# Node degrees of a graph layer: counting in the sorted edge list, in the layer's loop, in place of all-ones matmuls

## What was changed

Counts no longer come from PE. Edges are sorted, so a node's row end is the number of edges whose destination is at most that node. In the first 200 entries of the loop's main part, now a loop with 8 entries in its body, DVE handles one block of 128 nodes per 4 entries, one node per partition: it counts the chunks that begin at or before the node, POOL gathers that chunk's 512 destinations (4 KB per partition), and DVE counts in them. The remaining entries run in nine loops with 4 entries in the body, and between them stand one-off steps: row ends are transposed, written to DRAM and read back shifted by one, degrees are the difference, and the factors (1/deg, log, its inverse, and the root for the GCN layer) are made and stored there. `phase_n1` loads four factor rows in place of three and has no preparation of its own. The one-hot matrix is now made in one DVE instruction in place of two. The layer's semaphores are cleared and given back at its end.

```diff
+NEST = 25
+GAPS = 8
+
+
+def gap(g):
+    return 8 + 8 * NEST + 16 * g
+
+
+def pipeline_with(eng, T, stages, each, between):
+
+    U, D, o = 4, 8, bass.OrderedEngineSet([eng.engine])
+    for i in range(D):
+        for lag, f in stages:
+            if i >= lag:
+                f(Entry(i // U * U, i % U - lag))
+    with eng.bass.Fori(D, D + 8 * NEST, 8, engines=o) as i:
+        for k in range(8):
+            for lag, f in stages:
+                f(Entry(i, k - lag))
+            if each is not None and k % 4 == 3:
+                each((i - D) // 8 * 2 + k // 4, k // 4)
+    a = gap(0)
+    for g in range(GAPS + 1):
+        if g in between:
+            between[g]()
+        if g == GAPS:
+            break
+        with eng.bass.Fori(a, a + 16, U, engines=o) as i:
+            for k in range(U):
+                for lag, f in stages:
+                    f(Entry(i, k - lag))
+        a += 16
...
+            def row_ends():
+                e.wait_ge(s_rq, 1)
+                e.dma_start(RPD[1:NP + 1].rearrange("(b n) -> b n", n=128), rpt[:, 0, :]).then_inc(l_rp, 16)
+                e.dma_start(RPD[0:1].rearrange("(a n) -> a n", a=1), iotaW[0:1, 0:1]).then_inc(l_rp, 16)
+                e.wait_ge(l_rp, 32)
+                e.dma_start(rpt[:, 1, :], RPD[0:NP].rearrange("(b n) -> b n", n=128)).then_inc(l_rp, 16)
+
+            def factors():
+                e.wait_ge(s_nm, 1)
+                e.dma_start(DQ.rearrange("q (b n) -> b q n", n=128), nm[:, 0:4, :]).then_inc(l_dq, 16)
+
+            pipeline_with(e, T, [(0, loads)], None, {3: row_ends, 7: factors})
+            e.wait_ge(l_dq, 16)
...
+            def chunks(b, u):
+                wait(e, s_ix, b + 1)
+                e.sem_inc(s_pool, 1)
+                e.indirect_dma_start(LR[:, u, :], None, VL[0:EP, :].rearrange("(c x) k -> c (x k)", x=CH),
+                                     bass.IndirectOffsetOnAxis(ap=ix[:, u:u + 1], axis=0)).then_inc(l_lr[u], 16)
+
+            pipeline_with(e, T, [(0, gather)], chunks, {})
...
-                e.tensor_scalar(iob[:, q, :], iotaW[:, :], baseF[:, ds(j.at(), 1)], None, ALU.add).then_inc(s_iob, 1)
...
-                wait(e, s_iob, j.at(1))
-                e.tensor_tensor(oh[:, k, :, :], iob[:, q:q + 1, :].to_broadcast([128, 4, W]),
-                                meta[:, k, 4:8].unsqueeze(2).to_broadcast([128, 4, W]),
-                                ALU.is_equal).then_inc(s_d1, 1)
+                e.scalar_tensor_tensor(oh[:, k, :, :], iotaW[:, :].unsqueeze(1).to_broadcast([128, 4, W]),
+                                       baseF[:, ds(j.at(), 1)],
+                                       meta[:, k, 4:8].unsqueeze(2).to_broadcast([128, 4, W]),
+                                       ALU.add, ALU.is_equal).then_inc(s_d1, 1)
...
-                d4(j, S1v, 3, 0, s_p2, s_d4a, keep(e, regs, j, base_of(e, tb, j)))
+                d4(j, S1v, 2, 0, s_p2, s_d4a, keep(e, regs, j, base_of(e, tb, j)))
...
+            def chunk_of_node(b, u):
+                e.tensor_scalar(fit[:, 0:NCH], ob[:, 1, :], nval[:, ds(b, 1)], None, ALU.is_le, ALU.add,
+                                accum_out=cq[:, u, 0:1]).then_inc(s_cn, 1)
+                wait(e, s_cn, 2 * b + 1)
+                e.tensor_scalar(cq[:, u, 1:2], cq[:, u, 0:1], -1.0, 0.0, ALU.add, ALU.max).then_inc(s_cn, 1)
+                wait(e, s_cn, 2 * b + 2)
+                e.tensor_copy(ix[:, u:u + 1], cq[:, u, 1:2]).then_inc(s_ix, 1)
+
+            def row_end(b, u):
+                wait(e, l_lr[u], 16 * (b // 2 + 1))
+                e.tensor_scalar(fit[:, :], LR[:, u, 0:2 * CH:2], lim[:, ds(b, 1)], None, ALU.is_lt, ALU.add,
+                                accum_out=cs[:, u:u + 1]).then_inc(s_re, 1)
+                wait(e, s_re, b + 1)
+                e.scalar_tensor_tensor(rpf[:, ds(b, 1)], cq[:, u, 1:2], float(CH), cs[:, u:u + 1],
+                                       ALU.mult, ALU.add).then_inc(s_rf, 1)
+                chunk_of_node(b + 2, u)
+
+            def degrees():
+                e.wait_ge(l_rp, 48)
+                ch(e.tensor_tensor(nt[:, 0, :], rpt[:, 0, :], rpt[:, 1, :], ALU.subtract))
+                ch.sync()
+                ch(e.tensor_scalar(nt[:, 1, :], nt[:, 0, :], 1.0, None, ALU.max))
+                ch(e.tensor_scalar(nt[:, 2, :], nt[:, 0, :], 1.0, None, ALU.add))
+                ch(e.tensor_scalar(nm[:, 3, :], nt[:, 0, :], 1.0, None, ALU.min))
+                ch.raises(s_dg)
+                ch(e.reciprocal(nm[:, 0, :], nt[:, 1, :]))
+                ch.sync()
+
+            def scales():
+                e.wait_ge(s_lg, 2)
+                ch(e.tensor_scalar(nm[:, 1, :], nt[:, 3, :], 1.0 / 2.5, None, ALU.mult))
+                ch(e.tensor_scalar(nt[:, 1, :], nt[:, 3, :], EPS, 1.0 / 2.5, ALU.max, ALU.mult))
+                ch(e.reciprocal(nm[:, 4, :], nt[:, 2, :]))
+                ch.sync()
+                ch(e.reciprocal(nt[:, 3, :], nt[:, 1, :]))
+                ch.sync()
+                ch(e.tensor_tensor(nm[:, 2, :], nm[:, 3, :], nt[:, 3, :], ALU.mult))
+                ch.raises(s_nm)
+
+            ch = Chain(e, s_v)
+            ch(e.tensor_scalar(lim[:, :], nval[:, 0:NB], 1.0, float(NB), ALU.add, ALU.mult))
+            ch.sync()
+            chunk_of_node(0, 0)
+            chunk_of_node(1, 1)
+            pipeline_with(e, T, [(7, d4b), (2, d2), (0, d1), (3, last), (4, d4a), (4, d3)], row_end,
+                          {4: degrees, 6: scales})
...
-                wait(e, s_d1, j.at(1))
                 if not j.first(2):
                     wait(e, s_p2, j.at(-1))
-                e.copy(ohb[:, q, :, :], oh[:, j.slot(4), :, :])
...
+            def logs():
+                e.wait_ge(s_dg, 1)
+                e.activation(nt[:, 3, :], nt[:, 2, :], ACT.Ln).then_inc(s_lg, 1)
+                e.wait_ge(s_lg, 1)
+                e.activation(nt[:, 2, :], nt[:, 2, :], ACT.Sqrt).then_inc(s_lg, 1)
+
+            def turned():
+                e.wait_ge(s_rt, 1)
+                e.copy(rpt[:, 0, :], BK[0][0:NB, 0:128]).then_inc(s_rq, 1)
+
+            def roots():
+                e.wait_ge(s_tq, 1)
+                e.copy(dinv[:, :], BK[0][:, 0:NB]).then_inc(s_dv, 1)
+
+            pipeline_with(e, T, [(5, a2), (1, masks), (2, a1)], None, {1: turned, 5: logs, 7: roots})
...
-                for a in range(3):
+                for a in range(2):
                     for s in range(4):
-                        lhs = EE[:, q, a, s * 128:(s + 1) * 128] if a < 2 else onesb[:, :]
-                        rhs = oh[:, k, s, :] if a < 2 else ohb[:, q, s, :]
-                        mm = e.matmul(S1[:, a * W:(a + 1) * W], lhs, rhs, start=(s == 0), stop=(s == 3))
+                        mm = e.matmul(S1[:, a * W:(a + 1) * W], EE[:, q, a, s * 128:(s + 1) * 128], oh[:, k, s, :],
+                                      start=(s == 0), stop=(s == 3))
...
+            def turn():
+                e.wait_ge(s_rf, NB)
+                e.wait_ge(s_a2, gap(1) - 5)
+                e.transpose(BK[0][0:NB, 0:128], rpf[:, :], ident[:, :]).then_inc(s_rt, 1)
+                e.wait_ge(s_rq, 1)
+
+            def turn_roots():
+                e.wait_ge(s_nm, 1)
+                e.wait_ge(s_a2, gap(7) - 5)
+                e.transpose(BK[0][:, 0:NB], nm[:, 4, :], ident[0:NB, 0:NB]).then_inc(s_tq, 1)
+                e.wait_ge(s_dv, 1)
+
+            pipeline_with(e, T, [(5, p3), (1, p1), (6, p4), (3, p2)], None, {1: turn, 7: turn_roots})
+    recycle(nc, used)
...
-        dq = sbt(ph, "dq", [128, 3, 3, 512])
-        nm = sbt(ph, "nm", [NB, 4, 128])
-        nt = sbt(ph, "nt", [NB, 4, 128])
+        dq = sbt(ph, "dq", [128, 3, 4, 512])
...
-            e.dma_start(DEG.rearrange("(a n) -> a n", a=1), acc[0:1, 2, :]).then_inc(s_dg, 16)
-            e.wait_ge(s_dg, 16)
-            e.dma_start(nt[:, 0, :], DEG.rearrange("(b n) -> b n", n=128)).then_inc(s_dg, 16)
...
-            e.wait_ge(s_dg, 32)
-            ch(e.tensor_scalar(nt[:, 1, :], nt[:, 0, :], 1.0, None, ALU.max))
-            ch(e.tensor_scalar(nt[:, 2, :], nt[:, 0, :], 1.0, None, ALU.add))
-            ch.raises(s_d1)
-            ch(e.reciprocal(nm[:, 0, :], nt[:, 1, :]))
...
-            ch(e.tensor_tensor_scan(inc[:, :], ones[0:NB, :], nt[:, 0, :], 0.0, ALU.mult, ALU.add))
...
-                ch(e.scalar_tensor_tensor(std[:, q, 0:n], acc[:, 2, c], 1.0, std[:, q, 0:n], ALU.min, ALU.mult))
+                ch(e.tensor_tensor(std[:, q, 0:n], dq[:, g % 3, 3, 0:n], std[:, q, 0:n], ALU.mult))
...
-            e.activation(nt[:, 3, :], nt[:, 2, :], ACT.Ln).then_inc(s_lg, 1)
-            e.wait_ge(s_lg, 1)
-            e.activation(nt[:, 2, :], nt[:, 2, :], ACT.Sqrt).then_inc(s_lg, 1)
```

More of the change, by code:

```diff
@@ L78, in pipeline @@
                 f(Entry(T, k - lag))
+NEST = 25
[25 more added lines that the diff above has]
+        a += 16
+    with eng.bass.Fori(a, T, U, engines=o) as i:
+        for k in range(U):
+            for lag, f in stages:
+                f(Entry(i, k - lag))
```

(94 more changed lines are left out.)

## The computation

```python
e = relu(concat([x[src], x[dst], edge_feat]) @ W_pre + b_pre)   # 206250 x 128
deg = segment_sum(ones, dst)
safe = maximum(deg, 1.0)
s = segment_sum(e, dst); mean = s / safe
var = relu(segment_sum(e * e, dst) / safe - mean * mean)
std = sqrt(var + EPS)
mx, mn = segment_max(e, dst), segment_min(e, dst)      # mean, mx, mn, std are 0 where deg == 0
agg = concat([mean, mx, mn, std])
logd = log(deg + 1.0)
amp = agg * (logd / 2.5)
att = agg * where(deg > 0, 2.5 / maximum(logd, EPS), 0.0)
h = relu(concat([x, agg, amp, att]) @ W_post1 + b_post1) @ W_post2 + b_post2 + x
x = layernorm(x + h)
# the later GCN layer divides by the root of its own degree, deg + 1 with the self loop,
# and finds a node's edges by row pointers, the running sum of deg
```

## The kernel as it stood

| | before |
|---|---|
| median of 3 runs | 7982.96 us |
| profiled execution, its time | 7992.71 us |
| profiled execution, its span | 7990.9 us |
| mean granted clock of PE | 0.784 |
| PE (matmul) busy | 5916.4 us, 74% |
| DVE busy | 4756.0 us, 60% |
| ACT busy | 2607.5 us, 33% |
| POOL busy | 3984.2 us, 50% |

### Its profile

One profiled execution on the slowest core, in us unless ns is written; L12 is line 12 of the kernel. 1 busy time (PEld: TensorE's weight loads), 2 busy tenths in 40 slices (PEclk: granted clock), 3 DMA queues, 4 the chain that ended last, 5 costly groups with the idle time before them and its releaser, 6 DMA issues. The chain is left out here.

```text
span 7990.9 us, 162918 instructions
## 1 busy us (share of the span) xinstructions
PE 5916.4 (74%) x37690; PEld 5063.6 (63%) x37690; DVE 4756.0 (60%) x13486; ACT 2607.5 (33%) x5785; POOL 3984.2 (50%) x4134
## 2 busy tenths in 40 slices
PE   5888888888888888856666665666767677776774
PEld 4888888888888887445555553455555555555554
DVE  4666666666666666743444445555555556555557
ACT  1333333333333333111111124333333333333335
POOL 3555545555555553066666633555555555555552
PEclk7999999999999999967777776666666666666666
DMA  5444444444444443311111111111111111111111
GB/s 133 111 111 109 111 108 111 110 109 110 110 111 109 111 111 95 91 47 43 43 43 43 42 32 37 37 37 39 37 39 37 38 37 39 37 38 37 37 38 43
DMA packets 618895, 551.80 MB, mean 69 GB/s; under 512 B 315487, under 2 KB 493864, under 8 KB 618511
## 3 DMA queue, kind: packets, MB, share of 16 engines
q0 software_dynamic: 131232, 271.53, 13.8%
q1 hardware_dynamic: 362264, 163.91, 8.9%
q10 hardware_dynamic: 125272, 115.10, 5.6%
HBM read 527.69 MB, written 22.31 MB: 69 GB/s over the span
## 5 line engine op out<-in xcount | busy, mean ns | idle before, releaser
L1674 POOL DMA_INDIRECT Gt<-TAB,metat x1632 | 1588.8, 974 | 1518.7 <-DMA ad<-ADT 700.3
L520 POOL DMA_INDIRECT G<-Atab,meta x1616 | 1529.1, 946 | 1524.6 <-DVE EE L555 822.5
L1166 POOL DMA_INDIRECT Gc<-XS,metac x832 | 801.9, 964 | 533.1 <-issue 297.5
L659 PE MATMUL S<-oh,EE 128*128 128x64 f32 x6464 | 822.0, 279 | 214.9 <-issue 132.5
L659 PEld LDWEIGHTS S<-oh,EE 128*128 128x128 f32 x6464 | 775.9, 195 | 280.9 <-issue 161.7
L624 ACT COPY BS<-BK 128x512 f32<-128x512 f32 x404 | 236.9, 586 | 1850.8 <-PE BK L669 1668.5
L680 PE MATMUL S<-ohl,BS 128*128 128x64 f32 x6464 | 785.5, 275 | 6.6 <-issue 4.4
L680 PEld LDWEIGHTS S<-ohl,BS 128*128 128x128 f32 x6464 | 776.6, 196 | 12.6 <-issue 11.2
L1869 PE MATMUL SR<-P,Gt 128*128 128x128 f32 x3264 | 738.6, 397 | 0.0
L555 DVE TENSOR_TENSOR EE<-Z,G 128x512 f32<-128x512 f32 x404 | 279.3, 691 | 771.2 <-remote 736.6
L1869 PEld LDWEIGHTS SR<-P,Gt 128*128 128x128 f32 x3264 | 629.5, 288 | 112.0 <-issue 112.0
(11 more groups left out here) (269 smaller groups left out, 11410.6 us busy)
## 6 DMA issues: line engine op xcount, KB each, us to landing
mm<-MM ACTq DMA_DIRECT2D x404, 256.0 KB
ZR<-in_eft SPq DMA_DIRECT2D x404, 128.0 KB
dstb<-in_lin SPq DMA_DIRECT2D x404, 128.0 KB
Gt<-TAB,metat POOLq DMA_INDIRECT x1632
G<-Atab,meta POOLq DMA_INDIRECT x1616
Gc<-XS,metac POOLq DMA_INDIRECT x832
ad<-ADT SPq DMA_DIRECT2D x816, 0.2 KB
WB<-Btab SPq DMA_DIRECT2D x404, 32.0 KB
```

What stands on the lines that cost most here:

```text
L520: e.indirect_dma_start(G[:, k, s, :], None, Atab, bass.IndirectOffsetOnAxis(ap=meta[:, k, s:s + 1], axis=0)).then_inc(l_g[k], 16)
L659: mm = e.matmul(S1[:, a * W:(a + 1) * W], lhs, rhs, start=(s == 0), stop=(s == 3))
L1166: e.indirect_dma_start(G[:, k, s, :], None, XS, bass.IndirectOffsetOnAxis(ap=meta[:, k, s:s + 1], axis=0)).then_inc(l_g[k], 16)
L1674: e.indirect_dma_start(G[:, k, s, :], None, TAB, bass.IndirectOffsetOnAxis(ap=meta[:, k, s:s + 1], axis=0)).then_inc(l_g[k], 16)
```

## Timing with the edit

Change in run time: +0.48%.

The changed kernel takes 8029.68 us (median of 17 runs, 7994.67 to 8062.57); the kernel before, run beside it, 7985.68 us. The ratio is 1.0048, with a 95% interval of 1.0032 to 1.0065: slower by about 0.5%. The profiled execution has a span of 8014.4 us against 7990.9 us.

What follows compares the result with a forecast made beforehand. PE was taken to set the pace in the first layer's loop. Gains of 65 us (matmuls), 70 (loop shape) and 10 (node part), less 25 for one-off steps, made 120 us: 7863 us, range 7770 to 7945.

Steps and rivals of the forecast that it cites:

- PE sets the pace, and what it sheds shortens the run: First layer's loop: PE bounds each entry; removing four bf16 matmuls per entry saves 50 to 80 us, say 65.
- What DVE takes on fits into its slack: First layer's loop: DVE's counting, 2 us per four entries, fits into its slack of 2.4 us per entry.
- The body of 8 entries spares gaps at the jump, 70 us: First layer's loop: 25 laps spared at 4 to 6 us each, 100 to 150 us, counted as 70.
- Node part and one-off steps: Preparation left out of node part gains 10 us; nine short loops, PE stalls, table changes and semaphore clearing cost 25.
- The slower side: First layer's loop: gaps at fresh loops and DVE's 2 us bursts outweigh the matmuls, giving 8050 us; chance of slower 0.05.

## Afterwards

### Why the prediction was wrong

Forecast were 7863 us, a gain of 120; measured were 8029.68 us against 7985.68, a loss of 44 us by the medians and of 38 us by the ratio (0.0048 of 7986 us).

The main cause: the entry time of the first layer is not set by PE but by a ring through POOL, a chain of waits that leads from one operation back to its own next start, and the change put one more gather into that ring. `EE`, DVE's addition of the gathered rows to the message sums, releases the four gather issues of a later entry on POOL (4.70 us). The next `EE` starts only some 1.2 us after the last of them, because PE's signal that its sums are done comes that late while POOL issues. With `EE` itself (0.69 us) and its release (0.80 us) that is 7.35 us in one entry of the trace and 7.47 on average over the entries that go this way, and taking work off PE does not shorten it. The change put one more issue of 0.94 us with 0.30 us of pause on POOL per four entries. With the counting moved ahead of the loop, the first 200 entries took 7.43 us each; with POOL's gathers alone back in the loop they took 7.73 us, as in the changed kernel, and with DVE's counts alone 7.40 us. 0.30 us by 200 entries is 60 us, against 5 us gained at the node part. Beside the kernel before, the 200 entries lost 43 us (7.73 us each against 7.51). Why they lost 43 and not 60 is not shown; the 7.43 us come from another chip than the 7.51.

- **"PE sets the pace, and what it sheds shortens the run": false, and the step on which all else stood.** It was read from PE's busy share of 877 us in 1000 and its clock of 0.95. With the four all-ones matmuls and the cast put back into the changed kernel, the ratio to the kernel before went from 1.0048 to 1.0055, 5 us and within the noise, where 50 to 80 had been counted. With three gathers per entry in place of four, a quarter of the rows left out, the kernel before fell by 574 us, to 7284.7 us (one execution), and PE ran 991 of 1000 us at clock 1.00: it can do an entry in 6.0 us, so at 7.5 us it was waiting, in small pieces and at a lower clock. The signs were in the trace of the kernel before: in 1000 us DVE sat idle for 258 us before its 133 `EE` additions, nearly all with an unnamed releaser ("remote"), and POOL for 275 us before its gathers with "DVE EE" named as the releaser.
- **"What DVE takes on fits into its slack": right.** About 2 us of counting per four entries cost nothing with DVE alone (7.40 us per entry, with the counts and behind them).
- **POOL was left out of the sum.** The chunk gather was given no cost. It is one more DMA issue on an engine that looked half idle (503 us busy of 1000), and it cost 0.30 us per entry. The busy time counts issues alone; pauses of 0.30 us between them and the way round the ring were the rest.
- **"The body of 8 entries spares gaps at the jump, 70 us": nothing of it came.** With the counting out of the loop the part with 8 entries in its body took 7.43 us per entry and the part with 4 took 7.41. PE's gaps and the drop of its clock behind them do not come from the jump: with three gathers per entry the kernel before, with the same jump after every four entries, had 9 us of gaps in 1000 and clock 1.00.
- **Node part and one-off steps.** 10 us of gain had been estimated for the node part, 5 us came (18.0 us to 13.3 us from the last addition to the first operation). For the short loops, stalls, tables and the clearing of semaphores 25 us had been estimated. The clearing is in the 13.3 us; the others lie in the later part of the loop, which took 1460.6 us against 1459.1.
- **The slower side named for the wrong reason.** It blamed gaps at fresh loops and DVE's bursts, and gave 8050 us; the time came near that by luck, since the cause was neither: with DVE's bursts alone nothing was lost, and the part with the short loops lost 1.5 us. The chance of 0.05 for a slower end was low because POOL's issue was missing from the sum.

PE's clock shows why its busy share told so little. In 1000 to 2000 us the mean granted clock fell from 0.95 to 0.90, between the levels of 1.2 and 2.4 GHz, and PE's busy time rose from 877 to 888 us with four matmuls per entry fewer: matmuls that run at the lower level take longer (eight transposes of the loop 1.95 us in place of 1.07). Part of that fall belongs to the counting, not to the matmuls: with them put back the clock in 500 to 1500 us was 0.91, without them 0.89, in the kernel before 0.96. In the later part, without counting, 500 us (2000 to 2500) held 3461 matmul records at clock 0.92 in the changed kernel, 3731 at 0.95 in the kernel before and 3837 at 0.97 with the matmuls put back, and PE was busy for 439, 440 and 443 us of them. The Trainium skill, "TensorE: Matmul & The Clock Gate", section "What's actually happening", says that the gate follows how busy PE has been lately; the three stretches agree, the fewer matmuls the lower the clock. The Trainium skill, "Perfetto Trace Analysis", section "Summary: the profiler window per engine type", says that a matmul's end in the profile is an estimate and that the way of its semaphore is hidden from it. The rows of this case agree in that the signal is not in them; with POOL quiet it comes 0.01 us after the row's end, so the 2.49 us while POOL issues are not that way alone.

Left open: what in the chip holds PE's signal back while POOL issues. The traces show that it is so: with one more issue in the group the signal came later by as much, 1.26 us after the last issue in place of 1.16, though the matmuls had ended 4.18 us before the signal in place of 1.76. They do not show why, nor why 22 of 128 signals came earlier in the changed kernel. That it is the signal and not the matmul itself that is late rests on the matmul rows that follow, which start on time. Open too is why the counting costs 0.74 us per entry once there are three gathers, and why three gathers spared 1.42 us per entry where one issue is 1.25. One thing more lies in the ring: in the changed kernel and in every variant of it the first gather issue of a group takes 1.21 us in place of 0.95 in two to three groups of four, 0.18 us per entry, and in the changed kernel all 282 of these issues start while DVE makes the one-hot matrix by its new single instruction (so do 84 of the 95 that are not longer). The two instructions of before were never put back, so whether that instruction is the cause, and what it cost, is not shown. A deeper buffer for the gathered rows was not tried.

### What to carry to other kernels

Before counting work taken off the busiest engine, look for a ring: follow one operation to what it releases and back to its own next start, and add up the times; if they make the period, what lies in the ring counts, and an engine that is 88% busy may be beside it, as PE was here. A pipeline several entries deep does not rule a ring out; this one had four buffers for the gathered rows. Here one more gather per four entries cost its issue and its pause in full (1.25 us), although POOL was busy for half the time only, while 2 us of DVE work beside it were free. Leaving out one gather in four was worth 574 us, the removed matmuls 5 us, which noise could make as well. And give every instruction that a change adds a price in the sum, also on an engine that looks idle: the prediction failed by the one that it left out.

### What was not expected of the hardware

While POOL issues indirect gathers, signals of PE come late: in the kernel before 2.49 us (median of 253) after the matmul's end in the rows, and 1.14 us after POOL's last issue, against 0.01 us (22 cases) when POOL is quiet. In the changed kernel a fifth issue in the group moved the signal with it, and one signal in six came before the last issue. SyncE is slowed at the same time: in the loop of the kernel before, 836 of the register, load, semaphore and DMA-issue instructions of its sequencer took 0.60 to 0.78 us each (median 0.70), and all of them start within a gather group or in the 1.0 us behind it. Outside those stretches a semaphore instruction takes 0.02 us and a register instruction 0.03 to 0.04 (medians). Only a part of them is hit, about one in seven of those that start within these stretches.
